# The last batch's output projection, done in two halves around the last feed-forward products

### Which function is being tuned?

```python
xn = layernorm(x)                                    # x: 4 x 1024 x 256, fp32
q, k, v = split(xn @ w_attn + b_attn)                # 16 heads of 16
attn = softmax(causal(q @ k.T / 4)) @ v              # per head
attn = concat(heads) @ w_proj + b_proj               # the output projection
gate, up = xn @ Wg.T, xn @ Wu.T                      # 2048 wide, weights from 4-bit codes
ffn = (gelu_tanh(gate) * up) @ Wd.T                  # the down product
out = x + attn + ffn
```

### What was edited?

The steps `project` of the last batch are replaced by two kinds. Eight steps `project_first`, one per 128 tokens, stand in front of the last three feed-forward pieces (the two halves of the last down product and the add that reads `acc`); each multiplies the first eight heads into half a bank, in banks 4 to 7, which attention used until then. Four steps `project_second`, one per 256 tokens, stand at the end; each adds the last eight heads' matmuls to what is in its bank, and VectorE then adds all 512 columns to `res` at once. The transfer of the last group of heads has a semaphore of its own.

```diff
@@ program_steps
     steps += [(name, *last, 1) for name in HEADS_STEPS] + [("fetch_group", NG - 1)]
+    ffn_until(len(pieces) - 3)
+    steps += [("project_first", j) for j in range(TT)]
     ffn_until(len(pieces))
     for u in range(NU):
-        steps += [("project", B - 1, 2 * u), ("project", B - 1, 2 * u + 1), ("store", B - 1, u)]
+        steps += [("project_second", u), ("store", B - 1, u)]
@@ banks
+        last_bank = banks[4:8]
@@ SyncE
-                                     o_dram[B - 1, g, 32 * h:32 * h + HD, :]).then_inc(packed, 16)
+                                     o_dram[B - 1, g, 32 * h:32 * h + HD, :]).then_inc(
+                                         packed if g < NG - 1 else packed_end, 16)
...
-                    sp.wait_ge(v_free, vring[("project", b, 2 * u + 1)] + 1)
+                    if b < B - 1:
+                        sp.wait_ge(v_free, vring[("project", b, 2 * u + 1)] + 1)
+                    else:
+                        sp.wait_ge(last_added, u + 1)
@@ VectorE
+                elif s[0] == "project_second":
+                    u = s[1]
+                    r = ((B - 1) * NU + u) % RING
+                    dve.wait_ge(acc_read, B * NU)
+                    dve.wait_ge(last_full, u + 1)
+                    nc.vector.tensor_tensor(res[:, 2 * r:2 * r + 2, :], last_bank[u][:, :].rearrange("p (t h) -> p t h", h=H),
+                                            res[:, 2 * r:2 * r + 2, :], ALU.add).then_inc(last_added, 1)
@@ TensorE
+                elif s[0] == "project_first":
+                    j = s[1]
+                    if j == 0:
+                        pe.wait_ge(packed, ((B - 1) * NU * NG + (NG - 1) * GH) * 16)
+                        pe.wait_ge(v_free, len(vring))
+                        pe.wait_ge(w_free, len(wring))
+                    nc.tensor.matmul(last_bank[j // 2][:, (j % 2) * H:(j % 2 + 1) * H], OP_last[:, 0, j * P:(j + 1) * P],
+                                     WP[:, 0, :], start=(j % 2 == 0), stop=False, skip_group_check=True)
+                elif s[0] == "project_second":
+                    u = s[1]
+                    if u == 0:
+                        pe.wait_ge(packed_end, GH * 16)
+                    for j in range(2 * u, 2 * u + 2):
+                        last = nc.tensor.matmul(last_bank[u][:, (j % 2) * H:(j % 2 + 1) * H],
+                                                OP_last[:, 1, j * P:(j + 1) * P], WP[:, 1, :],
+                                                start=False, stop=True, skip_group_check=True)
+                    last.then_inc(last_full, 1)
```

More of the change, by code:

```diff
@@ L384, in build @@
         down_done, acc_read = sem("down_done"), sem("acc_read")
+        last_full, last_added, packed_end = sem("last_full"), sem("last_added"), sem("packed_end")
         block = own.enter_context(nc.Block())
@@ L1017, in _ @@
                             pe.wait_ge(wp_loaded, 16)
[L1018 to L1023, removed]
+                        wait(pe, packed, (b * NU + j // 2 + 1) * NG * 16)
                         for k in range(KT):
-                            last = nc.tensor.matmul(dst[:, 0:H], heads[:, k, tokens], WP[:, k, :],
+                            last = nc.tensor.matmul(dst[:, 0:H], OP[:, k, (j % 2) * P:(j % 2 + 1) * P], WP[:, k, :],
                                                     start=(k == 0), stop=(k == KT - 1))
```

### Where does the old version spend its time?

How to read it: one execution, slowest core, us unless ns; L and a number is a source line. 1 busy time by engine, 2 the same in 40 slices (tenths; PEclk the granted TensorE clock), 3 DMA queues, 4 the chain that set the end, 5 groups by cost and what they waited for, 6 DMA issues and landing times.

```text
span 1254.3 us, 22909 instructions
## 1 busy us (share of the span) xinstructions
PE 1162.2 (93%) x8396; PEld 855.9 (68%) x8396; DVE 865.2 (69%) x2239; ACT 759.7 (61%) x1550; POOL 504.5 (40%) x469
## 2 busy tenths in 40 slices
PE   5779899899999999899999999999999999999997
PEld 4668677667776776677776776767756666666666
DVE  7867776687859667585866767487686667677623
ACT  3674366566665566566665655656666555576772
POOL 3534543434443344534443343534434243433343
PEclk8889999999999999999999999999999999999999
DMA  6105011324231043413312133402422033302001
GB/s 153 43 25 185 19 52 59 88 67 118 88 94 48 11 134 102 111 60 89 98 52 68 35 106 116 113 23 68 134 80 65 10 119 102 102 9 66 22 26 51
DMA packets 71535, 94.48 MB, mean 75 GB/s; under 512 B 9984, under 2 KB 57984, under 8 KB 71424
## 3 DMA queue, kind: packets, MB, share of 16 engines
q1 hardware_dynamic: 63760, 86.54, 23.0%
q10 hardware_dynamic: 7664, 6.49, 1.7%
HBM read 48.57 MB, written 44.04 MB: 74 GB/s over the span
## 4 chain that ended last, share of the span: by engine, by line
PE 67%; DVE 18%; DMA 6%; issue 3%; ACT 2%; POOL 2%; SPq 1%; POOLq 0%; DVEq 0%; ACTq 0%
PE bank L927 21%; PE bank L1092 10%; PE bank L1053 10%; PE bank L1002 9%; PE bank L1038 8%; DVE bank L842 4%; PE bank L982 4%; DVE MX L840 3%; DMA QF<-in_L_attn_encodings 3%; DMA QS<-qk_parts 3%; PE bank L1025 2%; DVE A L893 2%; PE bank L992 2%; DVE A L887 1%; POOL A L624 1%
## 5 line engine op out<-in xcount | busy, mean ns | idle before, releaser
L694 ACT ACTIVATE PR<-bank 128x512 f32<-128x512 f32 (+3 forms) x768 | 369.7, 492 | 349.6 <-PE bank L1038 346.4
L624 POOL TENSOR_TENSOR A<-A,U 128x512 f32<-128x512 f32 x128 | 165.6, 1293 | 352.9 <-DVE A L893 352.9
L842 DVE CUSTOM_DVE_ANT_0 bank<-bank,causal 128x128 f32<-128x128 f32 (+3 forms) x512 | 249.0, 493 | 84.4 <-PE bank L1002 81.4
L1002 PE MATMUL bank<-KS,QS 96*128 96x512 bf16 (+3 forms) x768 | 238.9, 333 | 36.8 <-DVE MX L842 15.1
L1092 PE MATMUL bank<-WD,HI 128*128 128x256 f32 x1024 | 255.6, 316 | 17.3 <-POOL LO L629 13.2
L1038 PE MATMUL bank<-QS,KS 99*128 99x512 bf16 (+3 forms) x768 | 254.4, 338 | 5.3 <-DMA QS<-MT 3.9
L927 PE MATMUL bank<-xT,WG 128*128 128x256 f32 x1536 | 250.7, 302 | 5.3 <-DVE xT L801 5.3
L927 PE MATMUL bank<-xT,WU 128*128 128x256 f32 x1536 | 249.2, 300 | 0.0
L927 PEld LDWEIGHTS bank<-xT,WG 128*128 128x128 f32 x1536 | 211.1, 192 | 29.9 <-issue 19.7
L927 PEld LDWEIGHTS bank<-xT,WU 128*128 128x128 f32 x1536 | 208.8, 191 | 19.4 <-issue 9.6
L840 DVE TENSOR_REDUCE MX<-bank 128x1 f32<-128x512 f32 x256 | 175.7, 686 | 61.8 <-PE bank L1002 60.6
(11 more groups left out here) (105 smaller groups left out, 1200.5 us busy)
## 6 DMA issues: line engine op xcount, KB each, us to landing
KS<-qk_parts SPq DMA_DIRECT2D x30, 384.0 KB, 5.8
QS<-qk_parts SPq DMA_DIRECT2D x30, 384.0 KB, 6.8
qk_parts<-PX SPq DMA_DIRECT2D x28, 384.0 KB, 2.6
head_outputs<-OD SPq DMA_DIRECT2D x32, 256.0 KB, 2.0
qk_parts<-PX SPq DMA_DIRECT2D x28, 256.0 KB, 3.0
xn_parts<-PX SPq DMA_DIRECT2D x12, 512.0 KB, 3.5
xT<-xn_parts ACTq DMA_DIRECT2D x12, 512.0 KB, 3.9
res<-in_L_attn_encodings SPq DMA_DIRECT2D x20, 256.0 KB, 3.1
```

The costliest lines, as they stand in the source:

```text
L624: nc.gpsimd.tensor_tensor(A[:, i % 2, :], A[:, i % 2, :], U[:], ALU.mult).then_inc(product, 1)
L694: nc.scalar.activation(PR[:, t % 2, h, 0:512 - off], wbank[use % 2][:, 0:512 - off], ACT.Exp, scale=0.25).then_inc(w_free, 1)
L842: nc.vector.tensor_tensor_reduce(out=bank[:, 0:w], in0=bank[:, 0:w], in1=causal[:, 512 - w:], scale=1.0, scalar=LOWEST, op0=ALU.add, op1=A ...
L1002: last = nc.tensor.matmul(dst[:, 0:k1 - k0], QS[0:KS_ROWS, g % 2, h, qb * P:(qb + 1) * P], KS[0:KS_ROWS, g % 2, h, k0:k1], start=True, sto ...
```

### What were the times without the change?

| | before |
|---|---|
| time, median of 3 runs | 1255.52 us (1254.94 to 1255.72) |
| profiled execution | 1256.05 us, span 1254.3 us |
| TensorE busy | 1162.2 us, 93% of the span |
| VectorE, ScalarE, GpSimd busy | 69%, 61%, 40% |
| TensorE share of the chain that ended last | 67% |
| last projection (L1025), its 32 records | 1243.4 to 1251.2 us |
| granted clock, 1247.3 to 1251.2 us | 1.00 |
| transfer of the last four heads, issued | 1236.63 to 1238.34 us |

### Did it help?

New time over old: 0.9959, so close to no change.

The changed kernel takes 1251.47 us (median of 8 runs, 1249.36 to 1255.44) against 1255.62 us for the kernel before in the same comparison (8 runs, 1254.94 to 1259.95). The medians lie 4.15 us apart. The ratio, taken over all runs, is 0.9959, 95% interval 0.9942 to 0.9977: faster by 0.41%, some 5 us. In a second comparison (10 and 31 runs) it was 1251.51 against 1256.41 us, ratio 0.9970 (0.9951 to 0.9988).

What follows compares the result with a forecast made beforehand. The prediction took one chain through the last feed-forward block, projection, add and store to set the end. Moving 3.44 us and keeping the clock up gave 5.1 us, net about 4.6: 1250.9 us, range 1250.2 to 1252.6.

Steps and rivals of the forecast that it cites:

- Half of the projection leaves the end: At the kernel's end: eight of sixteen fp32 matmuls of the last output projection move ahead of the down products, saving 3.44 us.
- The early half fits the standstill: Before the last down products: inputs are ready, 3.44 us fit TensorE's gap of about 3.6, down products start at about 1241.0.
- The clock: Behind TensorE's gap: the clock should not fall, so down products gain about 0.75 us and the projection about 0.95 more.
- the wider add: Last add at the end: 512 columns, taking 0.69 us in place of 0.42, given back from the gain.
- queue of stores: At the end: four stores leave about 0.86 us apart instead of 1.72, so the last may queue for some tenths.
- Predicted net: Whole kernel: 5.1 us gained at the end, less the wider add and store queue, about 4.6 us or 0.37%.

### Why was the prediction right?

**Main cause.** The kernel became faster because TensorE does half of the last projection while it would otherwise wait for the last feed-forward block, and because this also keeps its clock up. From VectorE's last gelu step to the end of the span (the tail), the kernel before took 17.5 us in one profiled execution and 18.4 in another; the changed kernel took 12.7 in both. Of this, 3.45 us are the moved half and 1.6 to 2.6 the clock, less 0.27 for a wider last add.

**Half of the projection leaves the end: 3.44 us predicted, 3.45 measured.** Before, TensorE stood still for 3.6 us ahead of the last down products. With this standstill filled by eight matmuls whose results nobody reads, and the whole projection still at the end, the down products and the projection took 1.66 + 6.92 = 8.58 us. With the half really moved they take 1.66 + 3.47 = 5.13. Both have the granted clock at 1.00, so the difference of 3.45 us is the move alone.

**The early half fits the standstill.** The forecast was that its inputs are ready and that 3.44 us fit into 3.6. In the trace of the changed kernel it starts at 1238.51 us, right behind the down products of the block before, and takes 3.62 us. TensorE is then still idle for 0.18 us before GpSimd's LO, the last input that they wait for, releases the last down products. These start 4.19 us after VectorE's last gelu step, as before (4.18).

**The clock: 1.7 us predicted (0.75 + 0.95), 1.6 to 2.6 measured.** The mechanism held: with TensorE busy in the stretch, the granted clock stayed at 1.00 (2.4 GHz), where it had fallen to 1.2 GHz for part of the time after a standstill of 3.6 us. Filling the standstill alone shortened down products and projection from 10.19 us (2.36 + 7.83) to 8.58, by 1.61. But the price of the standstill was not the fixed amount that one trace suggested. In a second execution of the same kernel the clock fell sooner, already within the standstill, and the two took 11.14 us (2.90 + 8.24), 2.56 more than when filled. With the early half put back to the end and the standstill empty again, the same work took 10.22 us, 1.64 more than when filled.

The Trainium skill describes this in "TensorE: Matmul & The Clock Gate", under "HAM oscillation — how this bites in real kernels": a long enough wait puts TensorE back to the low clock, and the next group of matmuls starts slow. The second execution of the kernel before agrees: the granted clock was 0.50 over all twelve down products. The first does not agree to the letter. There the down products began at the full pace and slowed while they ran (start us, us, instruction; two matmuls each), which gives the average of 0.64:

```profile
1241.34 0.40 PE L1092 MATMUL bank<-WD,HI 128*128 128x256 f32 x2
...
1241.70 0.62 PE L1092 MATMUL bank<-WD,HI 128*128 128x256 f32 x2
```

With the standstill filled the clock was 1.00 throughout.

**What is given back: 0.27 us for the wider add, and no queue of stores.** The last add took 0.69 us in place of 0.42, as predicted. That the last store would queue for some tenths was wrong: from the end of the last add to the end of the span it was 2.6 us before (1251.73 to 1254.3) and 2.6 after (1248.21 to 1250.8), although the adds now follow each other 0.87 us apart for twice the data.

**The sum.** Predicted net: 4.6 us. In the first trace of each kernel the tail is 4.8 us shorter: 3.45 moved, 1.6 of clock, 0.27 given back. In the second of each it is 5.7 us shorter, with 2.56 of clock. The medians differ by 4.15 us in one comparison and 4.9 in the other, and the ratios over all runs, 0.9959 (0.9942 to 0.9977) and 0.9970 (0.9951 to 0.9988), make it 5.1 and 3.8 us; so whole times give the gain only to within a microsecond or two. The mechanism was forecast, term by term but for the stores. That the forecast of 1250.9 us came within 0.6 us of the measured 1251.47 is in part luck: single runs of the changed kernel lie between 1249.36 and 1255.44 us, and the clock's part was taken from one trace.

**What did not carry the gain.** With the split, the four banks and the wide adds kept, but the early half put back behind the down products, the kernel took 1256.09 us against 1256.41 (ratio 0.9997, 0.9977 to 1.0016), and its tail 17.8 us. Where the half stands is what matters; of the split itself no effect shows.

**What stays open.** In both pairs of traces the changed kernel came to its tail later than the kernel before, by 1.3 and 1.2 us. Two executions of one kernel scatter by as much (1.6 to 1.7 us). Both differences are complete 55 us ahead of the tail, where the two kernels walk the same steps, and in the first pair TensorE was busy for 2.7 us longer ahead of that point at a granted clock of 0.97 against 1.00. That speaks for chance; with two executions of each, a small cost far ahead of the tail is still not excluded. Why the clock fell at different points in different executions was not tried.

### What carries over to other kernels?

Where the last chain runs through other engines while TensorE stands still, look for work behind it whose inputs are already there, and compare its time at full clock with the standstill; if it fits, it leaves the end whole. Add to it what the standstill costs in clock behind it, read from the granted clock and the same matmuls elsewhere, and treat one trace's figure as a sample: here it was 1.6 us in two executions and 2.6 in a third. Judge a change of a few us at the end by the tail in the traces, since whole times of one kernel can scatter by more.

### What did the runs show that was not expected?

The same standstill of 3.6 us cost 1.6 or 2.6 us. In the dear case the clock had already fallen within it (granted clock 0.82 against 1.00). And the whole times scatter more than the three runs of before (1254.94 to 1255.72) had let appear: over 31 runs the kernel before took 1251.05 to 1261.96 us. In the two traces of the kernel before the tail accounts for 0.9 us of such differences; the starts of the tails lie 1.6 us apart. Two stretches, in both executions of the kernel before, show one thing that differs. First execution:

```profile
815.00:830.00 15.00, 12.67 (x88) 9.11 (x86) 11.65 (x35) 7.24 (x16) 4.80 (x6) 0.89 0.18 49
945.00:960.00 15.00, 12.31 (x101) 8.62 (x99) 7.45 (x23) 9.14 (x21) 4.81 (x6) 1.00 0.43 124
```

Second execution:

```profile
815.00:830.00 15.00, 12.04 (x90) 8.59 (x88) 12.02 (x35) 6.80 (x15) 4.29 (x5) 1.00 0.12 34
945.00:960.00 15.00, 12.81 (x91) 9.01 (x92) 8.34 (x23) 7.82 (x17) 5.61 (x6) 0.89 0.48 123
```

The clock fell in the first of these stretches in one execution and in the second in the other. How much of the scatter this makes was not tried.
